# Weight loads of expert tiles as a step of their own, six of them issued in attention, with small shifts in the schedule

**Profiler page.** One profiled execution on the slowest core, in us unless ns is written; L12 is line 12 of the kernel. 1 busy time (PEld: TensorE's weight loads), 2 busy tenths in 40 slices (PEclk: granted clock), 3 DMA queues, 4 the chain that ended last, 5 costly groups with the idle time before them and its releaser, 6 DMA issues.

```text
span 572.2 us, 11880 instructions
## 1 busy us (share of the span) xinstructions
PE 497.4 (87%) x3566; PEld 301.1 (53%) x3566; DVE 369.9 (65%) x1062; ACT 328.4 (57%) x661; POOL 373.8 (65%) x717
## 2 busy tenths in 40 slices
PE   2579999998999999999999998789799999999910
PEld 1245445453444444444444543258588888888800
DVE  4488777889789889888888889633446222222225
ACT  2227786776676676675675666565445555555500
POOL 6646576577877877887886876845757744544520
PEclk9999999999999999999999999879989999999965
DMA  2223234134224223224223202257945976665039
GB/s 60 70 66 97 67 89 119 56 86 123 75 82 129 78 81 110 89 84 112 88 67 111 93 26 69 69 174 242 301 132 185 310 231 193 190 203 165 24 121 319
DMA packets 56021, 71.31 MB, mean 125 GB/s; under 512 B 11278, under 2 KB 42738, under 8 KB 55958
## 3 DMA queue, kind: packets, MB, share of 16 engines
q1 hardware_dynamic: 51414, 62.02, 35.6%
q0 software_dynamic: 4544, 8.54, 4.4%
HBM read 36.96 MB, written 21.40 MB: 102 GB/s over the span
## 4 chain that ended last, share of the span: by engine, by line
PE 54%; DVE 17%; POOL 9%; issue 8%; SPq 5%; DMA 4%; ACT 1%; POOLq 0%; DVEq 0%; ACTq 0%
PE slots L707 11%; PE acc_bank L716 10%; PE acc_bank L648 7%; DVE row_max L880 7%; PE slots L616 6%; PE slots L633 6%; PE slots L612 4%; POOL z_dram L1150 3%; SPq L468 3%; PE misc L587 3%; POOL probs L1167 2%; DVE z L844 2%; DMA y_in<-y_dram 2%; POOL y_dram L1197 1%; DMA stack_q<-max_rows 1%
## 5 line engine op out<-in xcount | busy, mean ns | idle before, releaser
L766 ACT ACTIVATE probs<-slots 128x512 f32<-128x512 f32 (+1 forms) x352 | 186.0, 561 | 95.5 <-PE slots L633 93.3
L880 DVE TENSOR_REDUCE row_max<-slots 128x1 f32<-128x512 f32 (+3 forms) x352 | 208.9, 634 | 41.9 <-PE slots L616 39.5
L1167 POOL TENSOR_SCALAR_AFFINE_SELECT probs<-probs 128x128 f32<-128x128 f32 (+2 forms) x352 | 117.9, 356 | 47.5 <-ACT probs L766 43.5
L633 PE MATMUL slots<-stack_q,stack_k 128*128 128x256 bf16 (+3 forms) x512 | 125.7, 301 | 4.3 <-DMA stack_q<-max_rows 4.3
L616 PE MATMUL slots<-stack_k,stack_q 125*128 125x256 bf16 (+3 forms) x512 | 129.0, 306 | 0.0
L1197 POOL DMA_INDIRECT y_dram<-y,z_in x78 | 76.5, 981 | 69.4 <-DVE y L1049 53.4
L796 ACT ACTIVATE hidden<-slots,w_in 128x256 f32<-128x256 f32 x156 | 66.9, 475 | 69.5 <-PE slots L707 69.4
L612 PE MATMUL slots<-causal,ident_b 128*128 128x128 bf16 (+2 forms) x352 | 88.7, 252 | 16.0 <-DVE row_max L880 10.2
L648 PE MATMUL acc_bank<-probs,v 128*32 128x512 f32 (+3 forms) x1024 | 96.7, 452 | 2.3 <-POOL probs L1167 1.8
L612 PEld LDWEIGHTS slots<-causal,ident_b 128*128 128x128 bf16 x352 | 35.1, 100 | 97.3 <-DVE row_max L880 61.2
L1150 POOL DMA_INDIRECT z_dram<-z,pos x64 | 63.5, 992 | 30.5 <-DVE pos L976 16.2
(11 more groups left out here) (149 smaller groups left out, 487.9 us busy)
## 6 DMA issues: line engine op xcount, KB each, us to landing
w_in<-in_wpack SPq DMA_DIRECT2D x39, 516.0 KB, 4.1
o_dram<-oT SPq DMA_DIRECT2D x32, 256.0 KB, 2.2
stack_q<-parts SPq DMA_DIRECT2D x96, 64.0 KB
stack_k<-parts SPq DMA_DIRECT2D x96, 64.0 KB
z_in<-z_dram SPq DMA_DIRECT2D x39, 132.0 KB, 2.8
y_in<-y_dram SPq DMA_DIRECT2D x8, 512.0 KB, 7.5
xt<-in_x SPq DMA_DIRECT2D x8, 256.0 KB, 3.7
onT<-o_dram SPq DMA_DIRECT2D x8, 256.0 KB
```

What stands on the lines that cost most here:

```text
L633: mm = pe.matmul(cols[:, i, :], k[0:K2, hh, blk * P:blk * P + P], q[0:K2, hh, blk * P:T], start=True, stop=True)
L766: act.activation(probs_of(n), columns(n, slot), ACT.Exp, scale=SCALE).then_inc(s_exp, 1)
L880: dve.tensor_reduce(row_max[:, g % 2, heads[0]:heads[-1] + 1, w // P - 1], columns(n, slot), AX.X, ALU.max)\
L1167: pool.affine_select(out=diag, in_=diag, compare_op=ALU.is_ge, fill=0.0, base=0, pattern=[[0, len(heads)], [1, P]], channel_multiplier=-1) ...
```

**Timings so far.**

- time, median of 3 runs: 570.71 us (570.68 to 571.5)
- the profiled execution: 573.97 us, span 572.2 us
- busy share PE / DVE / ACT / POOL: 87% / 65% / 57% / 65%
- dispatch writes (L1150) x64, idle of POOL before them: 30.5 us, of it 16.2 us until pos (L976)
- weight load, 516 KB, issue to landing: 4.1 us
- row load, 132 KB, issue to landing: 2.8 us

**Computes.**

```python
x = x + attention(layernorm(x)) @ W_proj.T + b_proj
xf = layernorm(x)                                   # routed input
top_vals, top_idx = top_k(xf @ Wg, 2)
comb = (one_hot(top_idx) * softmax(top_vals)).sum(k) * alpha
for e in range(8):
    hdn = layernorm(xf) * ln_w[e] + ln_b[e]
    a = gelu(hdn @ fc1_w[e] + fc1_b[e])             # 128 -> 512
    y = a @ fc2_w[e] + fc2_b[e]                     # 512 -> 128
    out += y * comb[:, e]
x = x + out
```

**Modification.** load_tile is split: it keeps the load of the rows, and load_weights, with the two waits on attention of tile 0, loads the weights. The first six weight loads are placed at units 366 to 371; the load for tile i + 5 follows fc2 of tile i. So for tiles 17 to 21 the weights come ahead of the rows in SyncE's order. The second half of the stack loads stands one unit earlier, r_agg two, r_top one, and the dispatch of the first six batches three units later.

```diff
--- before.py
+++ after.py
@@ -37,13 +37,13 @@
 APPLY = (6, 6, 6, 6)
 SPLIT = ((11, 12, 16, 18), (17, 18, 26, 29))
 FIRST_HALF = ((15, 20, 22), (19, 28, 31))
-SECOND_HALF = ((29, 30, 31), (32, 33, 34))
+SECOND_HALF = ((28, 29, 30), (31, 32, 33))
 GROUP = {"max_parts": 11, "maxT": 17}
 BACK = {"residual": 40, "o_load": 45, "o_invert": 56, "o_spread": 61, "o_scale": 65,
         "proj": 68}
-ROUTE = (("r_stats", 102), ("r_agg", 105), ("r_z", 109), ("zT", 112), ("gate", 114), ("r_top", 118),
+ROUTE = (("r_stats", 102), ("r_agg", 103), ("r_z", 109), ("zT", 112), ("gate", 114), ("r_top", 117),
          ("r_exp", 119), ("r_copy", 114), ("r_comb", 122), ("rank", 124))
-DISPATCH, DISPATCH_STEP = 123, 3
+DISPATCH, DISPATCH_STEP = 126, 3
 TABLE = ("t_count", "t_span", "t_owner", "t_expert", "t_row")
 SLOTS = 6
 P_RING = 12
@@ -57,6 +57,7 @@
 Z_RING, W_RING, Y_RING = 12, 6, 8
 AUX = 8
 AHEAD = 5
+FIRST_WEIGHTS, WEIGHTS_STEP = 366, 1
 EARLIEST, FIRST_LOADS = 2, 374
 FIRST_TABLE = 357
 
@@ -114,6 +115,8 @@
             for step in TABLE:
                 at(n + DISPATCH, step, 1)
             at(n + DISPATCH, "pad_rows")
+    for i in range(W_RING):
+        at(FIRST_WEIGHTS + WEIGHTS_STEP * i, "w_load", i)
     for i in range(EARLIEST):
         at(FIRST_LOADS, "load", i)
     at(40, "init_rows")
@@ -190,6 +193,8 @@
                     add(("turn_y", i - 1))
             if place == 2 and i < TILES:
                 add(("fc2", i))
+                if W_RING <= i - 1 + W_RING < TILES:
+                    add(("w_load", i - 1 + W_RING))
             add(*placed.pop(3 * i + place, []))
         if i == EARLY - 1:
             read_misc()
@@ -536,21 +541,24 @@
 
             def load_tile(i):
                 late = list_of(i)
-                if i == 0:
-                    sp.wait_ge(s_pass1, G * UNITS)
-                    sp.wait_ge(s_pass2, (B - 1) * NG * UNITS)
                 sp.wait_ge(s_table, late + 1)
                 for j in range(2):
                     sp.wait_ge(s_disp[j], 16 * 2 * NT * (B if late else EARLY_BATCHES) // 2)
                 if late:
                     sp.wait_ge(s_rows, 16 * (E + 1))
                 row = sp.value_load(table[0:1, 0, i:i + 1], min_val=0, max_val=E * REGION)
-                expert = sp.value_load(table[0:1, 1, i:i + 1], min_val=0, max_val=E - 1)
                 if i >= Z_RING:
                     wait_added(sp, i - Z_RING)
                 sp.dma_start(z_in[:, i % Z_RING, :, :],
                              z_dram[bass.ds(row, TILE), :].rearrange("(p n) w -> p n w", p=P))\
                   .then_inc(s_zin[i % Z_RING], 16)
+
+            def load_weights(i):
+                if i == 0:
+                    sp.wait_ge(s_pass1, G * UNITS)
+                    sp.wait_ge(s_pass2, (B - 1) * NG * UNITS)
+                sp.wait_ge(s_table, list_of(i) + 1)
+                expert = sp.value_load(table[0:1, 1, i:i + 1], min_val=0, max_val=E - 1)
                 wait(sp, s_y, i + 1 - W_RING)
                 wait(sp, s_yT, i + 1 - W_RING)
                 sp.dma_start(weights(i), wpack[bass.ds(expert, 1), :, :].rearrange("a p w -> (a p) w"))\
@@ -558,7 +566,7 @@
 
             walk({"stack": stack_up, "init_ones": init_ones, "load_x": load_x, "maxT": store_max, "o_store": store_o,
                   "o_load": load_o, "o_invert": store_inverse, "o_spread": spread_inverse, "init_rows": init_rows, "pad_rows": pad_rows,
-                  "load": load_tile, "y_load": load_y, "out": store_out})
+                  "load": load_tile, "w_load": load_weights, "y_load": load_y, "out": store_out})
             sp.wait_ge(s_out, 16 * B)
```

**Estimate beforehand.** VectorE was taken to set attention's pace, with GpSimd holding it back once a batch. Terms -5.4 - 0.4 + 1.2 = -4.6 us from 570.7, rounded toward less gain, gave 566.8 us, range 563.5 to 571.3.

**After the run.** The edit cost 1.3% of the run time.

The changed kernel took 578.42 us (median of 10 runs, 575.76 to 582.85), the kernel before 570.86 us in the same session (570.47 to 573.7): a ratio of 1.0131, with a 95% interval of 1.0095 to 1.0167. It is slower by 7.6 us, where a gain of about 4 us was forecast. Its profiled execution took 582.25 us, with a span of 580.4 us, 8.2 us more than the span before. Ratios compare fast runs alone, which matters in one session: there five of 23 executions of the kernel before, 576.27 to 578.05 us, count as slow and are left out.

What follows compares the result with a forecast made beforehand.

Steps and rivals of the forecast that it cites:

- a later dispatch frees GpSimd, so VectorE gains at least its 0.90 us wait in each of six batches (-5.4 us): Attention: dispatch three units later ends GpSimd's 2.60 us stand and VectorE's 0.90 us rstd wait per batch; -5.4 us.
- early weights save the 0.42 us wait before the first tile (-0.4 us): Start of the expert tiles: weights are waited for 0.42 us before the first normalised tile; loading early saves 0.4 us.
- the projection waits less, and GpSimd's queue takes that back: Second last batch: freer SyncE shortens the projection's wait, but GpSimd's queued writes hold rstd_two at 411.56 us; gain given back.
- rows of tile 17 behind the weights of tile 21 (+1.2 us): Tile 17: rows issued behind tile 21's weights land at 459.6 us, where TensorE turned the tile at 458.37; 1.2 us lost.
- The way to the other side, 572.2 us: Attention and tile 17: another dispatch eats GpSimd's saving, VectorE gains nothing, stall plus slower clock gives 572.2 us; slower 0.12.

**Why the prediction was wrong.**

**The main cause.** The change was slower by 7.6 us (578.42 instead of 570.86 us) for two reasons, each of which costs time without the other. The first is the order of SyncE's loads: the rows of tiles 17 to 21 now wait behind the weights of tile 21. With that order alone put back the changed kernel took 573.9 us, 4.5 us less. The step from tile 16 to 17 took 7.06 to 7.86 us in the four traces with the new order and 5.68 or 5.69 us in the six with the old one. Of the 4.5 us the traces give 1.57 us to the later tile 17 and 1.69 us to TensorE's clock, which was granted at 0.75 and 0.50 behind the wait; the rest is not tied to the order by any trace. The second is the set of moved steps in attention: added alone to the kernel before, they took 572.95 us, ratio 1.0050 (1.0015 to 1.0085; 1.0026 with all executions of that session counted), and lengthened a batch from 44.03 to 44.44 us, 1.5 us over the four batches that show it. With these steps put back in the changed kernel it took 575.21 us, 3.2 us less. The early weights alone add 0.28%, with an interval that reaches zero. The split of the loads alone, with the new order and the early weights, took 573.97 us, 0.41% more than the kernel before. As a sum 0.41 + 0.50 is 0.91%, beside 1.31% measured. The intervals allow the difference of 0.4%, about 2.3 us, and no run settles it; the trace of the changed kernel has falls of the clock at 52 to 60 us (0.75 and 0.82) and at 386 to 390 us (0.50), and the trace with the load order put back, the same program up to there, has neither.

**Step: a later dispatch frees GpSimd, so VectorE gains at least its 0.90 us wait in each of six batches (-5.4 us).** This is the step that failed, with the wrong sign. The waits went as forecast: GpSimd's from 2.60 to 0.46 us, VectorE's from 0.90 to 0.19 us. But a batch got longer, because VectorE's own operations did. With the dispatch alone moved, the normalisation of z took 2.77 instead of 2.12 us, 0.65 us more, against 0.71 us saved in the wait, and a batch took 44.16 us. The prediction took the idle time of the setting engine as gain and its busy time as fixed; in the changed kernel VectorE's busy time in 44 us rose from 38.65 to 39.97 us with the same instructions. The term was also too large as a wait: VectorE's wait for rstd stands in four batches of the trace before, not six, with 1.55, 0.90, 0.90 and 0.90 us, 4.25 us in all. And the late dispatch brought a wait that the prediction did not count: SyncE stood 2.8 us for the last dispatch writes before it could issue the rows of tile 0. What that wait costs by itself no run shows.

**What lengthened them.** VectorE's product of two 128x4 tiles, a step of the routing, ran until a long tensor_tensor of GpSimd beside it ended: it took 0.16 us before and 1.12 us after, from 262.80 to 263.92 us, while GpSimd's addition of 128x512 ran from 262.62 to 263.90 us. With the routing steps r_agg and r_top moved alone it took 1.13 us too, and with the dispatch moved alone 0.16 us, so it is the earlier routing step that puts the two together. The Trainium skill, SBUF — State Buffer, section Who interferes with whom, says that a VectorE instruction with two SBUF inputs contends with a GpSimd instruction that reads SBUF, that the port pair the two share is an exclusive lock, and that the order of issue decides who blocks. With that the trace agrees: the addition started 0.18 us ahead of the product, and the product ended 0.02 us after it. For z, a tensor_scalar, the lengthening under GpSimd's splits is measured: with the dispatch alone 0.65 us more overlap and 0.65 us more length. The same cause is likely but not shown, as no run took the splits away. Which of the moved steps carries the cost in time is only half settled: by batch length 0.13 us for the dispatch, 0.08 us for r_agg and r_top, and 0.41 us together with the stack loads also moved; no run had the dispatch and the routing steps moved and nothing else.

**Step: early weights save the 0.42 us wait before the first tile (-0.4 us).** The wait went, and one of 1.6 to 2.1 us for tile 0's rows took its place in every kernel with early weights whose trace names it. With the early weights alone the rows took 5.3 us to land instead of 2.1 us, close behind six loads of weights, with the DMA share at 0.95 from 372 to 376 us instead of 0.18. Tile 0 was still 0.40 us early in that trace, the size of the term, but it didn't last: that kernel took 572.69 us beside 572.17 us.

**Step: the projection waits less, and GpSimd's queue takes that back.** The mechanism was right. In the changed kernel 1.40 us came back between tiles 5 and 7, and the wait for z grew from 3.07 to 4.43 us; tile 8 had lost 0.99 us of it. With the early weights alone the same 1.40 us came back and 1.94 us were lost by tile 8, part of it to the clock, granted at 0.52 behind the wait where it was 0.96 before.

**Step: rows of tile 17 behind the weights of tile 21 (+1.2 us).** The mechanism was right. The term measured 1.57 us in the changed kernel, 1.37 us with the split of the loads alone, and 1.46 and 2.17 us in the two other kernels with that order. The sum had nothing for the clock: in the changed kernel another 1.69 us went before tile 19, in the three others nothing. The wait is certain, the fall behind it is not.

**The way to the other side, 572.2 us.** The prediction's case for a loss named the right places (no gain for VectorE, and a stand at tile 17 with a slower clock behind), but put no price on VectorE losing. It fell 6 us short.

**Not priced: the stack loads one unit earlier.** They put the second store of maxima 2.4 us later and made TensorE stand 1.87 us near 53 us, with the clock at 0.75 and 0.82 behind it. With the stack loads alone put back the changed kernel took 578.11 us (4 runs) instead of 578.42, so no average loss is shown.

**What to carry to other kernels.**

When two loads of one queue are parted, follow the later of them through every place where the queue waits: one train of weights that waits for buffers holds up rows whose buffers had long been free. Time that a dependent engine saves in a wait is a gain only if its operations keep their length at the new place, so ask what the neighbour engine runs beside them; one small VectorE operation beside a long GpSimd tensor_tensor was seven times as long. A schedule of fixed places is read by its period: batch length and busy time per batch show 0.4 us clearly where run times spread over several us.

**What was not expected of the hardware.**

- A product of two 128x4 tiles on VectorE took 1.12 us instead of 0.16 us beside a GpSimd addition that had started 0.18 us earlier.
- A stand of TensorE of 1.36 us at tile 17 was followed by a granted clock of 0.75 and 0.50. Stands of 1.15, 1.25 and 1.95 us at the same place in three other kernels were followed by no loss, with 3.03 or 3.04 us from tile 17 to tile 18 as before.
- Executions of one program differ by several us, the longer ones at a lower mean granted clock: with the dispatch alone moved 572.5 and 572.9 us at 0.966 and 0.965, 578.4 and 578.8 us at 0.956.
- The rows of tile 0, 132 KB, took 5.2 to 5.8 us to land in the three kernels that issued them close behind six weight loads of 516 KB, instead of 2.1 us in the kernel before.
